# Two-layer graph network on one core: the second normalised tile is split into halves in SBUF and transposed by DMA

## The chip, the core and the metric

The kernel runs on one core of one Trainium2 chip. The metric is device time in microseconds (us) of one execution. The core has a matrix engine (TensorE, PE in the rows; its weight loads are PEld), a vector engine (VectorE, DVE), a scalar engine (ScalarE, ACT), a general engine (GpSimd, POOL), and an engine that here only issues DMAs (SyncE, SP). TensorE reads SBUF and writes PSUM; each engine runs its own instruction stream in order, and they meet at semaphores.

## What is computed

`x` is 3327 x 512 in float32, `adj` 3327 x 3327 in int32 with about 0.24% ones. Cut to what matters:

```python
# layer 0: attention over neighbours, 4 heads of 128
h = relu(layernorm(x))
x = x + attention(h, adj, W, a_self, a_neighs)
# layer 1: mean over at most 64 neighbours
h = relu(layernorm(x))
keep = (adj > 0) & (cumsum(adj > 0, axis=1) <= 64)
mean = (keep @ h) / max(keep.sum(1), 1)
xj = leaky_relu(mean @ W_nb.T + b_nb)
xi = leaky_relu(h @ W_line.T + b_line)
x = x + xi + where(keep.sum(1) > 0, xj, 0)
```

The kernel forms `y = h @ W_nb.T` first and takes the neighbour mean of `y` afterwards. Every float32 operand of a product is split in two float16 parts, high and low, and the product is three matmuls (high by high, high by low, low by high).

## The kernel before

The 3327 nodes are 26 tiles of 128 rows; tile `t = 2i + s` is written `(i, s)`, and `s` is also the number of the buffer of a pair that the tile uses. Four stages follow each other: the first normalisation with the product `h` (stage A), the attention rounds, a stage named `stage_c2` in the code, and the neighbour sums (`stage_d`). The change is in `stage_c2`.

In `stage_c2` each tile goes through these steps:

- SP reloads the tile of `x` (`load_x`), GpSimd adds it to the attention's result (`add_x`).
- VectorE adds the mean for empty rows and takes mean and variance (`x1_variance`); ScalarE takes the root (`std_`), VectorE makes scale and bias (`coefs`), ScalarE writes the normalised tile `hn_c2` in float32 (`relu`).
- TensorE transposes it in four 128 x 128 blocks into a PSUM bank (`transposes`); ScalarE writes the float16 high part of the transposed tile (`hT_high`), VectorE the low part (`hT_low`).
- TensorE makes two products of 12 matmuls each (`products`): first z (with `W_line`), then y (with `W_nb`).
- VectorE adds the bias to z and applies the leaky relu (`leaky_z`, two instructions); GpSimd adds the tile of x (`add_z`); ScalarE stores the sum by DMA (L761) and takes the high part of y (L762), both in `y_high`, which waits for y and for `add_z`; VectorE takes the low part of y (`y_low`).

The order on each engine is written out by hand, one call of `stage_c2(i, s)` after the other. For tile t, VectorE runs x1_variance(t+2), hT_low(t), y_low(t-2), coefs(t+2), leaky_z(t-1). ScalarE runs hT_high(t), y_high(t-2), std_(t+2), relu(t+1). GpSimd runs add_x(t+3), add_z(t-1). TensorE runs transposes(t), products(t-1). Every buffer of a tile exists twice, so tile t waits for the last reader of tile t-2. After the last product `stage_d` starts on TensorE.

Lines: L1134 is the transposes, L1154 to L1156 the matmuls of a product, L649 `hT_high`, L825 `hT_low`, L627 `relu`, L617 `std_`, L1069 `y_low`, L812 and L814 `coefs`, L1077 and L1082 `leaky_z`, L975, L801 and L806 `x1_variance`, L579 `add_x`, L595 `add_z`, L1348 `stage_d`, L416 `load_x`.

Of the kernel before, what the change touches and what calls it, by code (L numbers as in the profile page):

```python
# [50 lines left out]
def gnn_two_layers(nc, x, adj, W, a_self, a_neighs, W_nb, b_nb, W_line, b_line, out):  # L51
# [56 lines left out]
    with ExitStack() as ctx:  # L108
# [72 lines left out]
        T_BANK, Y_BANK, Z_BANK = (2, 5), (3, 7), (4, 6)  # L181
# [158 lines left out]
        s_x1 = sem("x1_done")  # L340
        s_z = sem("z_product_done")
# [16 lines left out]
        def ln_buffers(base, s):  # L358

            if base == 0:  # L360
                return hn_a[:, s, :], hT16_a[:, s, :, :], ps[:, s, :]
            return hn_c2[:, s, :], hT16_c2[:, s, :, :], ps[:, T_BANK[s], :]


# [47 lines left out]
        def _(sp):  # L412
# [86 lines left out]
            def reload(i, s, first, last):  # L499
                if not early(i):  # L500
                    sp.wait_ge(s_xo, i * 2 + s - 1)
                    load_x(i, s, s_x2)

            in_pairs(sp, reload)
# [109 lines left out]
        def _(act):  # L614
# [5 lines left out]
            def relu(i, s, base, src, semaphores):  # L620
# [6 lines left out]
                nc.scalar.activation(by_head(ln_buffers(base, s)[0]), src(i, s), ACT.Relu, bias=nbias[:, s:s + 1],  # L627
# [15 lines left out]
            def hT_high(i, s, base):  # L643
                t = i * 2 + s
                act.wait_ge(s_xT, t + (base + 1))
                if not early(i):
                    act.wait_ge(s_mm if base == 0 else s_yz, t - 1)
                _, hT16, bank = ln_buffers(base, s)
                nc.scalar.activation(hT16[:, 0, :], bank, ACT.Copy, scale=XS).then_inc(s_hi, 1)  # L649
# [6 lines left out]
            def stage_a(i, s, first, last):  # L656
                hT_high(i, s, 0)
# [109 lines left out]

            def stage_c2(i, s, first, last):
                if not early(i):
                    hT_high(i, s, LN_A)  # L770
                if early(i) and s == 1:
                    relu(1, 0, LN_A, x1_src, [(s_xT, LN_A)])
                if not early(i):
                    y_high(i - 1, s)
                if has_nxt2(i):
# [5 lines left out]
            relu(0, 0, LN_A, x1_src, [(s_xT, LN_A)])  # L781
            hT_high(0, 0, LN_A)
# [3 lines left out]
            hT_high(0, 1, LN_A)  # L786
# [8 lines left out]
        def _(dve):  # L795
# [26 lines left out]
            def hT_low(i, s, base):  # L822
                dve.wait_ge(s_hi, i * 2 + s + (base + 1))
                _, hT16, bank = ln_buffers(base, s)
                nc.vector.scalar_tensor_tensor(out=hT16[:, 1, :], in0=bank, scalar=XS, in1=hT16[:, 0, :],  # L825
                                               op0=ALU.mult, op1=ALU.subtract).then_inc(s_lo, 1)

# [11 lines left out]
            def stage_a(i, s, first, last):  # L839
                if not first and not last:  # L840
                    coefs(*nxt(i, s), 0)
                hT_low(i, s, 0)
# [218 lines left out]
            hT_low(0, 0, LN_A)  # L1061
# [23 lines left out]
            def stage_c2(i, s, first, last):  # L1085
                if early(i) and s == 1:
                    hT_low(0, 1, LN_A)
                if has_nxt2(i):
                    x1_variance(i + 1, s)
                if not early(i):  # L1090
# [36 lines left out]
        def _(pe):  # L1127
            def transposes(i, s, base):
                pe.wait_ge(s_hn, i * 2 + s + (base + 1))
                if not early(i):  # L1130
                    pe.wait_ge(s_lo, i * 2 + s + (base - 1))
                hn, _, bank = ln_buffers(base, s)
                for k in range(KT):
                    ins = nc.tensor.transpose(bank[:, k * P:(k + 1) * P], hn[:, k * P:(k + 1) * P], ident[:, :])  # L1134
# [34 lines left out]
            def stage_a(i, s, first, last):  # L1169
                if not first:  # L1170
                    transposes(i, s, 0)
# [15 lines left out]
            transposes(0, 0, 0)  # L1187
# [190 lines left out]
```

## Time and profile before

| | us |
|---|---|
| median of 3 runs | 1122.54 (1122.41 to 1124.09) |
| the profiled execution | 1124.64 |
| its span (first to last instruction) | 1122.8 |
| TensorE busy | 1062.6 (95%) |
| VectorE busy | 715.8 (64%) |
| ScalarE busy | 251.4 (22%) |
| GpSimd busy | 106.5 (9%) |
| `stage_c2`, first product to first matmul of `stage_d` | 672.97 to 823.11 |

The profile is one execution. A row of a timeline gives start, length, engine, line, operation and the tensors written and read, and in brackets how long the engine stood idle before it and on whom it waited. A start is exact to about a hundredth; matmul lengths overlap, so the pace of TensorE is read from the distance of starts. The same holds on the other engines, where an instruction can start while the one before it ends.

### The profile page before, as it was taken

What the parts mean: (1) busy time and instruction counts of PE and PEld (TensorE: products, weight loads), DVE (VectorE), ACT (ScalarE), POOL (GpSimd) and SP (SyncE); (2) the same over time, 40 slices, a digit from 0 to 9 for tenths busy, and PEclk for the clock granted to TensorE, in tenths of its full rate; (3) what the DMA queues carried; (4) which work ended last, traced back from release to release, by engine and by line L of the source; (5) the groups of instructions that cost most, each with busy time, mean ns of one, the idle gap of its engine ahead of it and who ended that gap; (6) DMA issues with size and microseconds to landing.
All of it is one profiled execution on the core that took longest, in us unless ns stands there. A gap on an engine that the chain in (4) does not pass through costs nothing.

```text
span 1122.8 us, 26860 instructions
## 1 busy us (share of the span) xinstructions
PE 1062.6 (95%) x11386; PEld 767.4 (68%) x11386; DVE 715.8 (64%) x956; ACT 251.4 (22%) x509; POOL 106.5 (9%) x97
## 2 busy tenths in 40 slices
PE   7999888699999999999898999999999999999998
PEld 5565688699898989999898984555544444444443
DVE  5787687688888888888687888788622111121212
ACT  6788565410202020100101013333300000000000
POOL 2333000100000000000000004444300000000000
PEclk8999999899999999999999999999999999999999
DMA  7887577600000000000000002222121111111111
GB/s 234 297 286 261 177 251 269 207 1 0 32 0 32 0 31 0 32 0 3 28 1 30 0 30 94 94 93 94 59 73 38 57 38 57 38 57 38 54 40 38
DMA packets 30397, 88.76 MB, mean 79 GB/s; under 512 B 3232, under 2 KB 5392, under 8 KB 30347
## 3 DMA queue, kind: packets, MB, share of 16 engines
q1 hardware_dynamic: 26603, 81.23, 21.6%
q10 hardware_dynamic: 3744, 6.82, 1.6%
q8 instruction: 36, 0.59, 0.2%
q14 instruction: 14, 0.11, 0.0%
HBM read 74.36 MB, written 13.68 MB: 78 GB/s over the span
## 4 chain that ended last, share of the span: by engine, by line
PE 79%; DMA 10%; ACT 4%; DVE 4%; issue 3%; SPq 0%; ACTq 0%; POOL 0%; DVEq 0%
PE ps L1348 26%; PE ps L1240 12%; PE ps L1238 12%; PE ps L1241 11%; DMA slots<-in_adj_dram 9%; PE ps L1155 5%; PE ps L1154 5%; PE ps L1156 5%; ACT slots L707 2%; PE ps L1134 1%; DVE work L909 1%; ACT work L640 1%; ACT aux L640 1%; PE ps L1141 0%; DVE slots L902 0%
## 5 line engine op out<-in xcount | busy, mean ns | idle before, releaser
L909 DVE SCALAR_TENSOR_TENSOR work<-work,words,adjT 128x1664 f32<-128x1664 f32 x208 | 405.4, 1952 | 68.3 <-PE ps L1241 65.9
L1348 PE MATMUL ps<-slots,adjT 128*128 128x512 f16 x1352 | 294.6, 379 | 0.0
L1238 PE MATMUL ps<-slots,work 128*128 (+1 forms) x1352 | 241.7, 221 | 13.6 <-ACT slots L707 9.2
L1238 PE MATMUL ps<-work 128*128 (+1 forms) x1352 | 242.6, 221 | 9.1 <-DVE work L909 8.8
L1348 PEld LDWEIGHTS ps<-slots,adjT 128*128 128x128 fp8e4 x1352 | 130.0, 96 | 164.5
L1240 PE MATMUL ps<-work 128*128 (+1 forms) x1352 | 240.8, 225 | 0.0
L1241 PE MATMUL ps<-work 128*128 (+1 forms) x1352 | 240.2, 220 | 0.0
L1240 PE MATMUL ps<-slots,work 128*128 (+1 forms) x1352 | 240.0, 225 | 0.0
L1241 PE MATMUL ps<-slots,work 128*128 (+1 forms) x1352 | 239.5, 220 | 0.0
L1112 DVE SCALAR_TENSOR_TENSOR work<-ps,rcnt,work 128x512 f32<-128x512 f32 x26 | 19.5, 750 | 232.2 <-PE ps L1348 232.2
L1238 PEld LDWEIGHTS ps<-slots,work 128*128 128x128 bf16 x1352 | 133.1, 98 | 17.6 <-issue 13.0
L1238 PEld LDWEIGHTS ps<-work 128*128 128x128 bf16 x1352 | 133.4, 99 | 12.8 <-issue 9.4
L1241 PEld LDWEIGHTS ps<-work 128*128 128x128 f16 x1352 | 136.0, 101 | 0.0
L1241 PEld LDWEIGHTS ps<-slots,work 128*128 128x128 f16 x1352 | 135.9, 101 | 0.0
L1240 PEld LDWEIGHTS ps<-work 128*128 128x128 bf16 x1352 | 133.5, 99 | 1.8
L1240 PEld LDWEIGHTS ps<-slots,work 128*128 128x128 bf16 x1352 | 133.3, 99 | 1.8
L707 ACT ACTIVATE slots<-ps,den 128x128 f32<-128x128 f32 x95 | 25.4, 402 | 290.2 <-DVE den L953 290.2
L579 POOL TENSOR_TENSOR slots<-work,slots 128x512 f32 (+1 forms) x26 | 30.8, 1185 | 457.0 <-ACT slots L707 390.9
L1154 PE MATMUL ps<-aux,work 128*128 128x512 f16 x156 | 59.4, 381 | 1.5 <-DVE work L825 1.5
L1156 PE MATMUL ps<-aux,work 128*128 128x512 f16 x156 | 59.5, 381 | 0.0
L1155 PE MATMUL ps<-aux,work 128*128 128x512 f16 x156 | 59.4, 381 | 0.0
L640 ACT ACTIVATE aux<-slots 128x1792 uint8<-128x1792 int32 (+1 forms) x26 | 41.4, 1593 | 36.0 <-DMA slots<-in_adj_dram 35.8
(136 smaller groups left out, 1100.7 us busy)
## 6 DMA issues: line engine op xcount, KB each, us to landing
slots<-in_adj_dram SPq DMA_DIRECT2D x25, 896.0 KB, 4.6
slots<-in_adj_dram SPq DMA_DIRECT2D x25, 767.5 KB, 5.4
z_rows<-work ACTq DMA_DIRECT2D x26, 256.0 KB, 2.0
work<-z_rows SPq DMA_DIRECT2D x26, 256.0 KB, 2.7
aux<-in_x_dram SPq DMA_DIRECT2D x25, 256.0 KB, 4.0
work<-in_x_dram SPq DMA_DIRECT2D x25, 256.0 KB, 2.7
out_dram<-work SPq DMA_DIRECT2D x25, 256.0 KB, 2.0
work<-r_rows SPq DMA_DIRECT2D x7, 832.0 KB, 4.2
```

What stands on the lines that cost most here:

```text
L579: nc.gpsimd.tensor_tensor(o, by_head(x_c2[s]), o, ALU.add).then_inc(s_xo, 1)
L640: nc.scalar.activation(dst[:, c0:c1], adj_i[:, c0:c1], ACT.Copy, scale=float(EDGE), accum_out=cnt2[:, ds(i + b * Q, 1), g]).then_inc(s_cas ...
L707: ins = nc.scalar.activation(slots[:, h, c * Q + m, 0:FH], acc(c, m)[:, 0:FH], ACT.Copy, scale=den[:, m:m + 1])
L909: nc.vector.scalar_tensor_tensor(out=Pt[:, s, :], in0=R[:, c, :], scalar=words[:, 1, h, ds(i + s * Q, 1)], in1=adjT[:, ds(i, 1), c * CW:(c ...
L1112: nc.vector.scalar_tensor_tensor(out=dt_[:, s, :], in0=ps[:, s, :], scalar=rcnt[:, ds(L, 1)], in1=bnb, op0=ALU.mult, op1=ALU.add).then_inc ...
L1154: nc.tensor.matmul(dst, x_hi, w_hi, start=(k == 0), stop=False)
L1155: nc.tensor.matmul(dst, x_hi, w_lo, start=False, stop=False)
L1156: return nc.tensor.matmul(dst, x_lo, w_hi, start=False, stop=(k == KT - 1))
L1238: nc.tensor.matmul(acc(c, m), p_hi, high, start=(fst and m % TPB == 0), stop=False, skip_group_check=True)
L1240: nc.tensor.matmul(acc(c, m), p_hi, low, start=False, stop=False, skip_group_check=True)
L1241: ins = nc.tensor.matmul(acc(c, m), p_lo, high, start=False, stop=lst, skip_group_check=True)
L1348: ins = nc.tensor.matmul(ps[:, s, :], edges, y16[:, 0:H, j // 2 + j % 2 * Q, part, :], start=(j == 0 and part == 0), stop=(j == NT - 1 and ...
```

## The change

The order of transposing and splitting is turned round, in `stage_c2` alone. ScalarE (`hn_high`) and VectorE (`hn_low`) split the normalised tile where it lies in SBUF, into one float16 row of 1024 per partition. SP then issues one transposing DMA a tile (`transpose_parts`), SBUF to SBUF, 128 x 1024 in float16, that writes both halves of the transposed tile. TensorE's four transposes a tile and the PSUM banks 2 and 5 for them are gone. `products` waits for the DMA. The DMA waits for `hn_low` and for the y product of the tile two before. On SP the reloads of x, which stood alone, now alternate with the transposes.

```diff
-        T_BANK, Y_BANK, Z_BANK = (2, 5), (3, 7), (4, 6)
+        hn16_c2 = view(work, 2 * CW + 4 * C, 2, 2 * C, dt=F16)
+        Y_BANK, Z_BANK = (3, 7), (4, 6)
 # SP
+            def transpose_parts(i, s):
+                t = i * 2 + s
+                sp.wait_ge(s_lo, LN_A + t + 1)
+                if i:
+                    sp.wait_ge(s_yz, t - 1)
+                sp.dma_start(hT16_c2[:, s, :, :].rearrange("p a (k n) -> p (a k) n", n=P), hn16_c2[:, s, :],
+                             transpose=True).then_inc(s_tr[s], HALVES)
+            for t in range(2, 5):
+                reload(t // 2, t % 2)
+            for t in range(NT):
+                transpose_parts(t // 2, t % 2)
+                if t + 5 < NT:
+                    reload((t + 5) // 2, (t + 5) % 2)
 # ScalarE
+            def hn_high(i, s):
+                act.wait_ge(s_hn, i * 2 + s + (LN_A + 1))
+                if not early(i):
+                    act.wait_ge(s_tr[s], i * HALVES)
+                nc.scalar.activation(hn16_c2[:, s, 0:C], hn_c2[:, s, :], ACT.Copy, scale=XS).then_inc(s_hi, 1)
             def stage_c2(i, s, first, last):
                 if not early(i):
-                    hT_high(i, s, LN_A)
-                if early(i) and s == 1:
-                    relu(1, 0, LN_A, x1_src, [(s_xT, LN_A)])
-                if not early(i):
                     y_high(i - 1, s)
 ...
                 if has_nxt2(i):
                     std_(i + 1, s, LN_A)
                 if not early(i) and not last:
-                    relu(*nxt(i, s), LN_A, x1_src, [(s_xT, LN_A)])
+                    relu(*nxt(i, s), LN_A, x1_src, x1_used)
+                    hn_high(*nxt(i, s))
 # VectorE
+            def hn_low(i, s):
+                dve.wait_ge(s_hi, i * 2 + s + (LN_A + 1))
+                nc.vector.scalar_tensor_tensor(out=hn16_c2[:, s, C:2 * C], in0=hn_c2[:, s, :], scalar=XS,
+                                               in1=hn16_c2[:, s, 0:C], op0=ALU.mult, op1=ALU.subtract).then_inc(s_lo, 1)
             def stage_c2(i, s, first, last):
                 if early(i) and s == 1:
-                    hT_low(0, 1, LN_A)
+                    hn_low(0, 1)
                 if has_nxt2(i):
                     x1_variance(i + 1, s)
-                if not early(i):
-                    hT_low(i, s, LN_A)
                 if not early(i):
                     y_low(i - 1, s)
                 if has_nxt2(i):
                     coefs(i + 1, s, LN_A)
+                if not first and not last:
+                    hn_low(*nxt(i, s))
                 if not first:
                     leaky_z(*prv(i, s))
 # TensorE
             def products(i, s):
                 t = i * 2 + s
-                pe.wait_ge(s_lo, t + (LN_A + 1))
+                pe.wait_ge(s_tr[s], i * HALVES + HALVES)
             def stage_c2(i, s, first, last):
                 if early(i) and s == 1:
-                    products(0, 0)
                     pe.wait_ge(s_ev, 2 * H * OWN)
                     pe.wait_ge(s_evs, 2 * H * SHARED)
-                transposes(i, s, LN_A)
-                if not first and not (early(i) and s == 1):
-                    products(*prv(i, s))
+                products(i, s)
```

How the instructions stand, in program order. VectorE, one tile of `stage_c2` in the middle of the stage, before (from `x1_variance` to `leaky_z`):

```order
L975 SCALAR_TENSOR_TENSOR slots<-hmean,empty,slots 128x4x128
L978 MEMSET spare 128x1
L801 BN_STATS stats<-slots 128x6
L806 BN_AGGR both<-stats 128x2
L825 SCALAR_TENSOR_TENSOR work<-ps,work 128x512
L1069 SCALAR_TENSOR_TENSOR slots<-ps,slots 128x4x128
L812 RECIPROCAL rstd<-std 128x1
L814 SCALAR_TENSOR_TENSOR nbias<-both,rstd 128x1
L1077 SCALAR_TENSOR_TENSOR work<-ps,work 128x512
L1082 SCALAR_TENSOR_TENSOR work<-work 128x512
```

The same tile on VectorE in the changed kernel, where L849 is `hn_low` and L1093 is `y_low`:

```order
L999 SCALAR_TENSOR_TENSOR slots<-hmean,empty,slots 128x4x128
L1002 MEMSET spare 128x1
L821 BN_STATS stats<-slots 128x6
L826 BN_AGGR both<-stats 128x2
L1093 SCALAR_TENSOR_TENSOR slots<-ps,slots 128x4x128
L832 RECIPROCAL rstd<-std 128x1
L834 SCALAR_TENSOR_TENSOR nbias<-both,rstd 128x1
L849 SCALAR_TENSOR_TENSOR work<-work 128x512
L1101 SCALAR_TENSOR_TENSOR work<-ps,work 128x512
L1106 SCALAR_TENSOR_TENSOR work<-work 128x512
```

The low part stood ahead of `y_low` and is now between `coefs` and `leaky_z`; it is that of the next tile.

ScalarE, one tile late in the stage, before (`hT_high`, store and high part of y, root, `relu`):

```order
L649 ACTIVATE work<-ps 128x512
L761 DMA z_rows<-work 128x512
L762 ACTIVATE slots<-ps 128x4x128
L617 ACTIVATE std<-both,eps 128x1
L627 ACTIVATE work<-slots,nbias,rstd 128x512
```

The same on ScalarE in the changed kernel, where L664 is `hn_high`:

```order
L776 DMA z_rows<-work 128x512
L777 ACTIVATE slots<-ps 128x4x128
L627 ACTIVATE std<-both,eps 128x1
L637 ACTIVATE work<-slots,nbias,rstd 128x512
L664 ACTIVATE work<-work 128x512
```

The high part was the first activation of a tile and is now the last, right behind the `relu` that it reads.

## Rows read from the trace of the kernel before

**Rows 1.** Busy time by stretch, `stage_c2` in steady state, then `stage_d`; columns named in the head.

```profile
core 0: us, PE busy (x) PEld busy (x) DVE busy (x) ACT busy (x) POOL busy (x), PEclk, DMA share, GB/s
686.10:823.20 137.10, 137.10 (x683) 68.38 (x681) 103.97 (x229) 48.61 (x93) 59.58 (x47) 1.00 0.24 85
```

**Rows 2.** Timeline of PE across one tile: start, length, engine, line, operation.

```profile
744.91 0.60 PE L1134 MATMUL ps<-ident,work 128*128 128x128 f32 x4
745.35 0.38 PE L1154 MATMUL ps<-aux,work 128*128 128x512 f16 x1
745.57 0.38 PE L1155 MATMUL ps<-aux,work 128*128 128x512 f16 x1
...
750.53 0.60 PE L1134 MATMUL ps<-ident,work 128*128 128x128 f32 x4
```

**Rows 3.** Timeline of DVE, from one `leaky_z` to the next.

```profile
742.53 0.69 DVE L1077 SCALAR_TENSOR_TENSOR work<-ps,work 128x512 f32<-128x512 f32 x1 [0.18 <-PE ps L1156]
743.25 0.69 DVE L1082 SCALAR_TENSOR_TENSOR work<-work 128x512 f32<-128x512 f32 x1
...
746.18 0.69 DVE L825 SCALAR_TENSOR_TENSOR work<-ps,work 128x512 f16<-128x512 f32 x1 [0.63 <-ACT work L649]
747.06 0.69 DVE L1069 SCALAR_TENSOR_TENSOR slots<-ps,slots 128x512 f16<-128x512 f32 x1 [0.18 <-ACT slots L762]
747.66 0.15 DVE L812 RECIPROCAL rstd<-std 128x1 f32<-128x1 f32 x1
747.85 0.16 DVE L814 SCALAR_TENSOR_TENSOR nbias<-both,rstd 128x1 f32<-128x1 f32 x1
748.14 0.69 DVE L1077 SCALAR_TENSOR_TENSOR work<-ps,work 128x512 f32<-128x512 f32 x1
```

**Rows 4.** Timeline of POOL in the same tile.

```profile
744.22 1.43 POOL L595 TENSOR_TENSOR work<-work,slots 128x512 f32<-128x512 f32 x1 [3.04 <-DVE work L1082]
```

**Rows 5.** Timeline of ACT in the same tile.

```profile
745.55 0.60 ACT L649 ACTIVATE work<-ps 128x512 f16<-128x512 f32 x1 [3.30 <-PE ps L1134]
745.96 0.34 ACTq L761 DMA_DIRECT2D z_rows<-work  x1
746.43 0.60 ACT L762 ACTIVATE slots<-ps 128x512 f32 x1 [0.28 <-issue]
746.92 0.28 ACT L617 ACTIVATE std<-both,eps 128x1 f32<-128x1 f32 x1
747.11 0.80 ACT L627 ACTIVATE work<-slots,nbias,rstd 128x512 f32 x1
```

**Rows 6.** One line's instructions: ACT from SBUF to float16 (2048 columns, then 129).

```profile
L668 ACT ACTIVATE work<-work x1: 1893/1893/1893, 7.8 to 7.8; 128x2048 f16<-128x2048 f32 x1
L689 ACT ACTIVATE work<-slots,Kj x52: 388/432/493, 121.3 to 354.2; 128x129 f16<-128x129 f32 x52
```

**Rows 7.** DMA of 665 to 825: queue with packets, MB, share of 16 engines; issues.

```profile
q1 hardware_dynamic: 3758, 6.82, 13.3%
z_rows<-work ACTq DMA_DIRECT2D x26, 256.0 KB, 2.0
work<-in_x_dram SPq DMA_DIRECT2D x24, 256.0 KB, 2.7
```

**Rows 8.** Timeline of DVE at the start of the stage.

```profile
672.23 0.68 DVE L825 SCALAR_TENSOR_TENSOR work<-ps,work 128x512 f16<-128x512 f32 x1
...
679.08 0.18 DVE L806 BATCH_NORM_AGGREGATE both<-stats 128x2 f32<-128x6 f32 x1
...
683.33 0.68 DVE L1077 SCALAR_TENSOR_TENSOR work<-ps,work 128x512 f32<-128x512 f32 x1
```

**Rows 9.** Timeline of PE: first product, second transposes, first matmul of `stage_d`.

```profile
672.97 0.39 PE L1154 MATMUL ps<-aux,work 128*128 128x512 f16 x1 [1.47 <-DVE work L825]
...
681.39 0.66 PE L1134 MATMUL ps<-ident,work 128*128 128x128 f32 x4 [2.11 <-ACT work L627]
```

**Rows 10.** Timeline of PE at the end of the stage.

```profile
823.11 9.09 PE L1348 MATMUL ps<-slots,adjT 128*128 128x512 f16 x41
```

**Rows 11.** Busy time by stretch at the start: first product, gap, second product (columns as in Rows 1).

```profile
673.00:678.30 5.30, 5.30 (x24) 2.23 (x24) 4.83 (x13) 1.08 (x3) 3.24 (x4) 1.00 0.29 103
678.30:682.00 3.70, 1.26 (x10) 1.00 (x10) 2.69 (x10) 1.80 (x4) 1.06 (x1) 1.00 0.46 145
682.00:686.10 4.10, 4.10 (x13) 1.51 (x11) 3.59 (x9) 0.78 (x2) 1.28 (x1) 0.58 0.00 1
```

More of the change, by code:

```diff
@@ L340, in gnn_two_layers @@
         s_x1 = sem("x1_done")
+        s_tr = [sem(f"x1_parts_transposed{s}") for s in range(2)]
         s_z = sem("z_product_done")
@@ L497, in _, with reload @@
                 sp.wait_ge(c_gev, UNITS)
-            def reload(i, s, first, last):
-                if not early(i):
-                    sp.wait_ge(s_xo, i * 2 + s - 1)
-                    load_x(i, s, s_x2)
-            in_pairs(sp, reload)
+            def reload(i, s):
+                sp.wait_ge(s_xo, i * 2 + s - 1)
+                load_x(i, s, s_x2)
+            def transpose_parts(i, s):
[11 more added lines that the diff above has]
+                    reload((t + 5) // 2, (t + 5) % 2)
             sp.wait_ge(s_zt, NT)
@@ L766, in x1_src @@
                 return tile_of(slots, i + s * Q)
+            x1_used = [(s_lo, LN_A)]
             def stage_c2(i, s, first, last):
                 if not early(i):
-                    hT_high(i, s, LN_A)
-                if early(i) and s == 1:
-                    relu(1, 0, LN_A, x1_src, [(s_xT, LN_A)])
-                if not early(i):
                     y_high(i - 1, s)
+                if early(i) and s == 0:
+                    std_(1, 0, LN_A)
+                    return
+                if early(i):
+                    relu(1, 0, LN_A, x1_src, x1_used)
+                    hn_high(1, 0)
                 if has_nxt2(i):
@@ L785, in _ @@
             relu(0, 1, LN_A, x1_src, [])
-            hT_high(0, 1, LN_A)
+            hn_high(0, 1)
             in_pairs(act, stage_c2, peel=2)
@@ L841, in stage_a @@
                     coefs(*nxt(i, s), 0)
-                hT_low(i, s, 0)
+                hT_low(i, s)
                 if not first:
@@ L1060, in _ @@
             normalise(H - 1, 1, 0)
-            hT_low(0, 0, LN_A)
+            hn_low(0, 0)
             normalise(H - 1, 1, 1)
@@ L1127, in _, with transposes @@
         def _(pe):
-            def transposes(i, s, base):
-                pe.wait_ge(s_hn, i * 2 + s + (base + 1))
+            def transposes(i, s):
+                pe.wait_ge(s_hn, i * 2 + s + 1)
                 if not early(i):
-                    pe.wait_ge(s_lo, i * 2 + s + (base - 1))
-                hn, _, bank = ln_buffers(base, s)
+                    pe.wait_ge(s_lo, i * 2 + s - 1)
                 for k in range(KT):
-                    ins = nc.tensor.transpose(bank[:, k * P:(k + 1) * P], hn[:, k * P:(k + 1) * P], ident[:, :])
+                    ins = nc.tensor.transpose(ps[:, s, k * P:(k + 1) * P], hn_a[:, s, k * P:(k + 1) * P], ident[:, :])
                 ins.then_inc(s_xT, 1)
@@ L1170, in stage_a @@
                 if not first:
-                    transposes(i, s, 0)
+                    transposes(i, s)
                     adj_half(*prv(i, s), 0, adj8_a)
@@ L1186, in _ @@
                 ins.then_inc(s_wt0, 1)
-            transposes(0, 0, 0)
+            transposes(0, 0)
             pe.wait_ge(s_atc, 1)
```

32 lines of the change are left out of this document (13 added, 19 removed).

## The prediction

> **What bounds the kernel now.** I read the stretches first: from 686 to 823 us TensorE is busy for all of 137.1 us at a granted clock of 1.00, while VectorE has 104 us, GpSimd 60 and ScalarE 49 [rows 1]. So `stage_c2` looks bound by TensorE alone. The timeline of TensorE gives its pace: four transposes start at 744.91, the product's first matmul at 745.35, the next tile's transposes at 750.53, so a tile is 0.44 us of transposes and 5.18 us for 24 matmuls, 5.62 together [rows 2].
>
> Then I followed the other engines for one tile, since an engine with slack in its sum can still sit in a loop without slack. `leaky_z` starts at 742.53 on VectorE and its second half ends at 743.94 [rows 3]. GpSimd's `add_z` waits for that and runs from 744.22 to 745.65 [rows 4]. ScalarE's store of z waits for GpSimd, is issued at 745.96, and the high part of y behind it in the queue starts at 746.43 [rows 5]. VectorE's `y_low` waits for that, starts at 747.06, `coefs` follows, and the next `leaky_z` starts at 748.14 [rows 3]. That is a closed loop, from one tile's `leaky_z` to the next one's: 748.14 - 742.53 = 5.61 us, with no idle time ahead of its last step. Of the loop a tile ahead of this one, 0.18 us was a wait for the z product [rows 3]. So a second bound of 5.4 to 5.6 us a tile lies right under TensorE's 5.62. The busy shares don't show it, since it passes from engine to engine.
>
> **What the change takes away.** 26 times 0.44 us of transposes on TensorE, 11.4 us, all of it on the path as long as TensorE is the bound. A product then costs 5.18 us.
>
> About this the Trainium skill, "TensorE: Matmul & The Clock Gate", Part 4: PE-mode transpose, gives some 275 ns for a 128 x 128 transpose in a kernel's context. The row has 0.44 us for four of them, 0.11 each, since they overlap; by the page's figure the gain would be 26 x 1.1 = 28.6 us, and the trace doesn't bear that out.
>
> **What it adds to the loop.** The order on VectorE is now y_low, coefs, hn_low of the next tile, leaky_z. Before, hT_low stood ahead of y_low, where VectorE was waiting anyway (0.63 us for ScalarE, then 0.18 [rows 3]). hn_low waits for hn_high, hn_high for relu, and on ScalarE relu stands behind y_high, which waits for `add_z`, which waits for `leaky_z`. So the loop is now leaky_z, add_z, store, y_high, std_, relu, hn_high, hn_low, next leaky_z:
>
> - `leaky_z` start to the start of the high part of y: 746.43 - 742.53 = 3.90 [rows 3, 5]. The part before it doesn't change. I take 3.88, as the parities differ by some hundredths.
> - from there to the start of relu: 747.11 - 746.43 = 0.68; relu itself 0.80 [rows 5].
> - handoff to hn_high on the same engine: not in the trace. A handoff between engines is 0.03 (high part of y ends 747.03, `y_low` starts 747.06 [rows 3, 5]) to 0.31 (GpSimd to the store [rows 4, 5]). I take 0.05, since ScalarE is not issuing a DMA there.
> - hn_high, 512 columns from SBUF to float16: not in the trace. From PSUM it takes 0.60, relu from SBUF 0.80 [rows 5]. The line through 129 columns in 0.43 and 2048 in 1.89 gives 0.72, through the shortest, 0.39, 0.69 [rows 6]; those of 129 take their scale from a tensor as relu does, this one a constant. I take 0.65, bounds 0.60 and 0.80.
> - handoff to hn_low 0.03 (as L649 to L825, 746.15 to 746.18 [rows 3, 5]), and from the start of hn_low to the start of leaky_z 0.61 (as L1069 to L812, 0.60 [rows 3]). hn_low itself should take the same 0.69 as L1082, which reads SBUF as well.
>
> Sum 3.88 + 0.68 + 0.80 + 0.05 + 0.65 + 0.03 + 0.61 = **6.70 us a tile**, bounds 6.6 and 7.1. TensorE needs 5.18 and VectorE no more than before, so the loop becomes the bound, and TensorE waits 1.5 us a tile. The transposes that left TensorE save nothing.
>
> **The DMA.** SP waits for hn_low and issues. The trace has no transposing DMA. Bounds for issue to landing, L: the plain ones of the same 256 KB take 2.0 and 2.7 us [rows 7]. From above: a packet of queue 1 costs 0.133 x 16 x 160 / 3758 = 0.091 us, for at most 2 KB [rows 7]; if the DMA moves 1024 pieces of 256 bytes at this price each, that is 64 x 0.091 = 5.8 us over 16 engines, and with the fixed 2.0 it is 7.8. Neither is nearer, so I take the middle, **4.9**. It lies beside other work: hn_low of tile t+1 is done while TensorE is still at an earlier tile, and the loop does not pass through the DMA. It would only matter by its double buffer: the transpose of t waits for the y product of t-2, so a tile costs at least (L + 0.15 + 5.18) / 2 = 5.1 us, and this passes 6.70 at L = 8.1.
>
> **SP's queue.** Behind each transpose stands the reload of x five tiles on, which waits for add_x of t+3. That GpSimd does right after add_z of t-2, some 4.3 us behind hn_low of t (0.61 + 1.41 + 0.28 + 1.43, then add_x); SP is free again 2 us ahead of the next hn_low. The x tile has more than a period to land. Nothing waits.
>
> **The ends.** Start: bn_aggr of tile 2 ends at 679.26 [rows 8]; std_, coefs, relu and hn_high of tile 2 end near 681.5, but VectorE first has hn_low(1), x1_variance(3) (to 682.2) and coefs(3) behind its own std_ (to 682.9), then hn_low(2) and leaky_z(0) at 683.5, against 683.33 before [rows 8]. The first z product is there in time: hn_low(0) ends at 672.9 [rows 8], the DMA at 678.0, and 12 matmuls take 2.6 us or, at half clock, twice that. From leaky_z(0) to leaky_z(23) are 23 loops: 683.5 + 23 x 6.70 = 837.6, and 0.6 for GpSimd's first three, which lie outside the repeated code and take somewhat longer: 838.2. hn_low(25) ends at about the same moment (838.3), then 0.15 of handoffs, 4.9 for the DMA, 5.2 for the product: `stage_d` starts at 848.5. Before it was 823.11 [rows 10]. **Sum: +25.4 us.** `stage_d` itself doesn't change.
>
> The profiled execution took 1124.64 us, span 1122.8; it becomes 1150.0. It lies 2.1 above the median of 1122.54, so I forecast **1148**.
>
> **Rivals.**
>
> *TensorE stays the bound* (the side opposite to my forecast). If some step of the loop overlapped where I have it in series, so that it took under 5.18, the gain of 11.4 us would be real, less 3.8 for the start: the second product waits for hn_low(1) at 680.6 and the DMA, 685.7, where before it began at 681.9, behind the transposes at 681.39 [rows 9]. That gives 1115. The point from which the kernel is faster at all is a loop of 5.60 us. Against it: the loop before measured 5.61 with nothing but additions made to it. For it: only that I read the waits of one tile. 5%, and 3% for something that lands within 0.2%.
>
> *The transpose is slow.* Over L = 8.1 the double buffer is the bound. At L = 10.4, a third above my upper bound, a tile costs (10.4 + 0.15 + 5.18) / 2 = 7.9: the second product ends near 696, 12 pairs of 15.7 later it is 885, which is +62 and 1184. For it: the trace has no such transfer, and 1024 small pieces may cost more than 0.091 us each. Against it: the queues are only a quarter busy [rows 1]. 14%.
>
> Beside this rival stands the Trainium skill, "VectorE: DVE Perf Modes", The three transpose paths: 1309 ns for one 128 x 128 block by DMA against 390 on TensorE. Eight blocks in a row would be an estimated 10.5 us, that is this rival's case; a page on the same path, "Advanced Engine Details and Errata", X-Bar Transpose (TRN2), calls it as fast as a plain DMA, which would be the lower bound. No run here shows either yet.
>
> *TensorE's clock falls.* TensorE would wait 1.5 us in each 6.7. At the start a gap of 1.47 us was followed by 5.3 us at clock 1.00 [rows 9, 11]; after 2.4 us of idle time in 3.7 us it was 0.58 for 4.1 us, near the lower of its two levels [rows 11]. At that level a product takes some 10.3 us, over the loop's 6.7. If it fell for a third of the stage, that is about 9 tiles at 3.6 us more, 33 us, and 1181. The gap of 1.5 us looks like the first case. 5%.
>
> **Chances.** Loop as forecast 73%, own range 1141 to 1160 (loop 6.6 to 7.1, L 2.0 to 7.8). The range of 80% reaches below to 1139 for a loop a little better than the row sum, and above to 1172 for a DMA a little over 8.1 us and some loss of clock. About 0.2% is what a measurement can tell from no change: faster 5%, same 3%, slower 92%.
>
> **What would show it.** Right: starts of leaky_z some 6.7 us apart; TensorE idle 1.5 us a tile with the DMA or the low part named; ScalarE waiting for GpSimd ahead of the high part of y in every tile; hn_low waiting on hn_high, hn_high right behind relu; `stage_d` starting near 848. Wrong: leaky_z 5.2 apart, or TensorE's starts in pairs with the DMA named each time and over 8 us from issue to landing. The length of hn_high and L are the two terms that I could not read.

## The result and the profile after

The changed kernel takes 1147.88 us (median of 4 runs, 1144.80 to 1151.76) against 1123.32 us (4 runs, 1122.41 to 1124.23): a ratio of 1.022, 95% interval 1.0186 to 1.0255. It is slower by 24.6 us. The forecast was 1148.

The profiled execution took 1146.73 us with a span of 1144.9, 22.1 more than the span before. All of that lies in `stage_c2`. Measured from VectorE's first step after the last attention round (670.84 us before, 670.70 after) to the first matmul of `stage_d`, the stage takes 152.3 us before and 174.5 us after. In the changed kernel the lines have new numbers: L1101 and L1106 are `leaky_z`, L1093 `y_low`, L849 `hn_low`, L777 the high part of y, L776 the store of z, L637 `relu`, L664 `hn_high`, L605 `add_z`, L589 `add_x`, L1177 to L1179 a product's matmuls, L1367 `stage_d`, L506 the transposing DMA, L413 `load_x`.

The chief lines of the page of the changed kernel (busy us, share of the span, instructions):

```profile
PE 1054.7 (92%) x11282; PEld 754.4 (66%) x11282; DVE 716.2 (63%) x956; ACT 252.3 (22%) x509; POOL 106.5 (9%) x97
...
q1 hardware_dynamic: 54059, 88.05, 24.3%
```

TensorE has less work (1054.7 us against 1062.6) in a longer span. Queue 1 carried 27456 packets more than before (26603 before), 1056 a transpose: the 1024 pieces of 256 bytes that the prediction assumed, and 32 of 4 bytes besides.

The stretch from 720 to 800 us, changed kernel (columns as in Rows 1):

```profile
720.00:800.00 80.00, 64.08 (x288) 27.22 (x288) 52.75 (x119) 25.35 (x48) 30.31 (x25) 1.00 0.43 117
```

Now no engine is full: TensorE 80%, VectorE 66%, ScalarE 32%, GpSimd 38%. That is how a bound looks that passes from engine to engine.

VectorE from one `leaky_z` to the next but one, which answers to [rows 3]:

```profile
737.74 0.68 DVE L1101 SCALAR_TENSOR_TENSOR work<-ps,work 128x512 f32<-128x512 f32 x1
...
742.15 0.69 DVE L1093 SCALAR_TENSOR_TENSOR slots<-ps,slots 128x512 f16<-128x512 f32 x1 [1.39 <-ACT slots L777]
...
743.78 0.69 DVE L849 SCALAR_TENSOR_TENSOR work<-work 128x512 f16<-128x512 f32 x1 [0.68 <-ACT work L664]
744.39 0.68 DVE L1101 SCALAR_TENSOR_TENSOR work<-ps,work 128x512 f32<-128x512 f32 x1
745.11 0.69 DVE L1106 SCALAR_TENSOR_TENSOR work<-work 128x512 f32<-128x512 f32 x1
...
750.54 0.69 DVE L849 SCALAR_TENSOR_TENSOR work<-work 128x512 f16<-128x512 f32 x1 [0.68 <-ACT work L664]
751.15 0.68 DVE L1101 SCALAR_TENSOR_TENSOR work<-ps,work 128x512 f32<-128x512 f32 x1
```

`leaky_z` starts at 737.74, 744.39 and 751.15: 6.65 and 6.76, mean 6.71. Over fourteen tiles of the middle it is 6.71 too. GpSimd and ScalarE in the same tile, which answer to [rows 4, 5]:

```profile
746.08 1.43 POOL L605 TENSOR_TENSOR work<-work,slots 128x512 f32<-128x512 f32 x1 [4.10 <-DVE work L1106]
```

```profile
747.82 0.34 ACTq L776 DMA_DIRECT2D z_rows<-work  x1
748.28 0.60 ACT L777 ACTIVATE slots<-ps 128x512 f32 x1 [4.53 <-POOL work L605]
748.78 0.28 ACT L627 ACTIVATE std<-both,eps 128x1 f32<-128x1 f32 x1
748.96 0.80 ACT L637 ACTIVATE work<-slots,nbias,rstd 128x512 f32 x1
749.88 0.63 ACT L664 ACTIVATE work<-work 128x512 f16<-128x512 f32 x1
```

The loop can be read off row by row: `leaky_z` 744.39, `add_z` 746.08, store 747.82, high part of y 748.28, `relu` 748.96, `hn_high` 749.88, `hn_low` 750.54, `leaky_z` 751.15. ScalarE stands idle 4.53 us and then everything that the next tile needs hangs on its burst.

The waits of the stage in the changed kernel (engine and line waiting, on what; us in total, times, longest):

```profile
ACT slots L777 <- POOL work L605: 101.9, 23, 5.5
DVE slots L1093 <- ACT slots L777: 36.5, 25, 2.4
PE ps L1177 <- DMA work<-work: 34.8, 21, 9.4
DVE work L849 <- ACT work L664: 15.2, 23, 0.7
```

The third line says that TensorE waits for the DMA, and so it does, in nearly every tile. But the DMA is only the last link ahead of TensorE; what starts it late is `hn_low`. The experiments below separate the two.

The transposing DMA, its issues in the stage (count, median us from issue to landing), beside the plain reload:

```profile
work<-in_x_dram SPq DMA_DIRECT2D x24, 256.0 KB, 2.8
work<-work SPq DMA_TRANSPOSE x26, 3.0
```

It is almost as quick as a plain transfer of the same size; 1.24 us of the 3.0 is SP's own time for the issue. The 27456 extra packets cost queue 1 some 570 us of engine time (24.3% of 16 times 1144.9 less 21.6% of 16 times 1122.8), an estimated 0.021 us each, a quarter of the 0.091 by which I had bounded them.

### The profile page after: what moved, and what is told of

Read it like the earlier page. It is cut to its first block, busy times and chain, and to the rows that moved or that the text cites. A ratio compares the mean times of both kernels' runs of the same rounds, so it can differ in the third digit from the quotient of the medians.

```text
span 1144.9 us, 26573 instructions
## 1 busy us (share of the span) xinstructions
PE 1054.7 (92%) x11282; PEld 754.4 (66%) x11282; DVE 716.2 (63%) x956; ACT 252.3 (22%) x509; POOL 106.5 (9%) x97
## 3 DMA queue, kind: packets, MB, share of 16 engines
q1 hardware_dynamic: 54059, 88.05, 24.3%
## 4 chain that ended last, share of the span: by engine, by line
PE 68%; DMA 9%; issue 7%; ACT 6%; DVE 5%; POOL 4%; ACTq 1%; SPq 0%; POOLq 0%; DVEq 0%
PE ps L1367 26%; PE ps L1263 13%; PE ps L1261 12%; PE ps L1264 11%; DMA slots<-in_adj_dram 8%; POOL work L605 3%; ACT slots L722 2%; PE ps L1177 1%; PE ps L1178 1%; PE ps L1179 1%; ACT work L637 1%; DVE work L1106 1%; DVE work L1101 1%; DVE work L933 1%; ACT work L664 1%
## 5 line engine op out<-in xcount | busy, mean ns | idle before, releaser
L1367 PE MATMUL ps<-slots,adjT 128*128 128x512 f16 x1352 | 294.6, 379 | 0.0
L1367 PEld LDWEIGHTS ps<-slots,adjT 128*128 128x128 fp8e4 x1352 | 130.0, 96 | 164.5
L1261 PEld LDWEIGHTS ps<-work 128*128 128x128 bf16 x1352 | 133.3, 99 | 12.5 <-issue 9.0
L1177 PE MATMUL ps<-aux,work 128*128 128x512 f16 x156 | 59.8, 383 | 34.8 <-DMA work<-work 34.8
L589 POOL TENSOR_TENSOR slots<-work,slots 128x512 f32 (+1 forms) x26 | 31.0, 1192 | 457.9 <-ACT slots L722 391.8
L1179 PE MATMUL ps<-aux,work 128*128 128x512 f16 x156 | 59.6, 382 | 0.0
L1177 PEld LDWEIGHTS ps<-aux,work 128*128 128x128 f16 x156 | 15.3, 98 | 60.9 <-issue 25.5
```

The costliest lines, as they stand in the source:

```text
L589: nc.gpsimd.tensor_tensor(o, by_head(x_c2[s]), o, ALU.add).then_inc(s_xo, 1)
L1177: nc.tensor.matmul(dst, x_hi, w_hi, start=(k == 0), stop=False)
L1179: return nc.tensor.matmul(dst, x_lo, w_hi, start=False, stop=(k == KT - 1))
L1261: nc.tensor.matmul(acc(c, m), p_hi, high, start=(fst and m % TPB == 0), stop=False, skip_group_check=True)
L1367: ins = nc.tensor.matmul(ps[:, s, :], edges, y16[:, 0:H, j // 2 + j % 2 * Q, part, :], start=(j == 0 and part == 0), stop=(j == NT - 1 and ...
```

## The experiments

The before kernel ran beside each group on its chip: 1124.7 us for the first and third group, 1124.9 for the second. "Stage" is the span from the end of the attention to `stage_d` as above, "tile" the mean distance of `leaky_z` starts over fourteen tiles of the middle, both of the profiled execution. The changed kernel itself is set against the runs of the kernel before in the section on the result.

| kernel | tile, us | stage, us | median, us | ratio to before (95%) |
|---|---|---|---|---|
| before | 5.62 | 152.3 | | |
| changed | 6.71 | 174.5 | 1147.9 | 1.022 (1.019 to 1.026) |
| leaky_z before the low part | 5.32 | 145.8 | 1117.5 | 0.994 (0.992 to 0.997) |
| leaky_z before y_low | 5.90 | 158.3 | 1132.0 | 1.007 (1.005 to 1.008) |
| before, low part late | 5.95 | 159.0 | 1131.0 | 1.006 (1.004 to 1.007) |
| transpose 1.7 us later | 6.72 | 178.3 | 1151.8 | 1.024 (1.022 to 1.026) |
| all orders moved | 5.18 | 144.1 | 1115.6 | 0.993 (0.991 to 0.994) |
| leaky_z before the low part, first transpose first | 5.33 | 145.6 | 1117.0 | 0.995 (0.993 to 0.997) |
| GpSimd writes only | 5.18 | 144.5 | 1120.6 | 0.996 (0.994 to 0.997) |
| changed, first transpose first | 6.71 | 174.1 | 1146.2 | 1.019 (1.017 to 1.021) |
| one buffer | 11.94 | 311.6 | 1284.5 | 1.142 (1.139 to 1.145) |
| high part twice | 7.19 | 186.4 | 1158.3 | 1.030 (1.027 to 1.032) |
| high part twice, all orders moved | 5.18 | 144.5 | 1115.9 | 0.993 (0.990 to 0.995) |

(The 5.62 of the kernel before is TensorE's, [rows 2]; its `leaky_z` starts are 5.1 to 5.6 apart in the first ten tiles and 5.62 from there on.)

**Is it the loop or the DMA?** My theory is the loop through four engines. The rival is that TensorE can't be fed through a DMA. The first experiment leaves the DMA alone and swaps two calls on VectorE:

```diff
                 if has_nxt2(i):
                     coefs(i + 1, s, LN_A)
-                if not first and not last:
-                    hn_low(*nxt(i, s))
                 if not first:
                     leaky_z(*prv(i, s))
+                if not first and not last:
+                    hn_low(*nxt(i, s))
```

> The changed kernel with one swap on VectorE: leaky_z now stands ahead of the low part (y_low, coefs, leaky_z, low part). Loop theory: the low part, and with it std_, relu and the high part, drop out of the loop; it is then leaky_z, add_z, y_high, y_low, coefs, some 5.4 to 5.6 us a tile in place of 6.7, stage_d starts near 819 and the kernel takes 1116 to 1122 us. Rival, that TensorE is held by the transposing DMA itself: the period stays near 6.7 and the time near 1147, since the DMA is issued no earlier.

Measured: 5.32 us a tile, 1117.5 us. The swap of two neighbouring calls gives back the 24 us and 6 more; the rival predicted 1147 and falls. The changed kernel with its DMA is faster than the kernel before, once `leaky_z` doesn't wait for the low part. What bounds this version is no longer a loop: from 720 to 800 us VectorE is busy for 77.8 of 80 us and waits for ScalarE in hardly any tile, so the 5.32 is VectorE's own sum, part of it the long operations explained under the miss below.

**The same placing without any DMA.** In the kernel before, the low part moves behind `coefs`, nothing else:

```diff
-                if not early(i):
-                    hT_low(i, s, LN_A)
                 if not early(i):
                     y_low(i - 1, s)
                 if has_nxt2(i):
                     coefs(i + 1, s, LN_A)
+                if not early(i):
+                    hT_low(i, s, LN_A)
```

> The kernel before (TensorE transposes, no transposing DMA) with only the place of the low part on VectorE changed: from ahead of y_low to between coefs and leaky_z. Loop theory: 0.61 us are added to the loop of 5.4 to 5.6, so 6.0 to 6.2 us a tile in place of 5.62, and 1131 to 1137 us. Rival, that only TensorE's work counts there: 1122.5, no change.

Measured: 5.95 us a tile, a little under the 6.0 to 6.2 expected, and 1131.0 us, at the quick end of the range. From `leaky_z` to `leaky_z` in its trace:

```profile
743.17 0.68 DVE L1077 SCALAR_TENSOR_TENSOR work<-ps,work 128x512 f32<-128x512 f32 x1
...
747.60 0.69 DVE L1069 SCALAR_TENSOR_TENSOR slots<-ps,slots 128x512 f16<-128x512 f32 x1 [1.41 <-ACT slots L762]
...
748.47 0.69 DVE L825 SCALAR_TENSOR_TENSOR work<-ps,work 128x512 f16<-128x512 f32 x1
749.07 0.68 DVE L1077 SCALAR_TENSOR_TENSOR work<-ps,work 128x512 f32<-128x512 f32 x1
```

`y_low` waits and the low part adds 0.60 behind it. 5.95 less 0.60 puts the unaltered loop at 5.35, so part of the 5.61 that I had read as the loop before was a wait for the z product that left no idle time in the rows. The trace of the kernel before shows the same twice over. First, in [rows 3] `leaky_z` (748.14) starts 0.29 us behind the start of L814 (747.85), where elsewhere it is 0.08: the other 0.21 is the wait. Second, early in the stage the first `leaky_z` comes late, the z products lie ready, and `leaky_z` runs at the pace of the loop alone:

```profile
709.73 0.16 DVE L814 SCALAR_TENSOR_TENSOR nbias<-both,rstd 128x1 f32<-128x1 f32 x1
709.81 0.69 DVE L1077 SCALAR_TENSOR_TENSOR work<-ps,work 128x512 f32<-128x512 f32 x1
...
715.22 0.69 DVE L1077 SCALAR_TENSOR_TENSOR work<-ps,work 128x512 f32<-128x512 f32 x1
...
720.53 0.68 DVE L1077 SCALAR_TENSOR_TENSOR work<-ps,work 128x512 f32<-128x512 f32 x1
```

These are 5.41 and 5.31 apart, mean 5.36; from 731 us on TensorE's 5.62 holds. The placing alone costs some 6 us. The rest of the 24 comes from the chain through `std_`, `relu` and `hn_high`, which only the new order of splitting and transposing makes.

**More time in the loop, in an engine that is mostly idle.** One more copy on ScalarE ahead of the high part. It reads the same tile and goes to an unused PSUM bank:

```diff
+                if not early(i):
+                    nc.scalar.activation(ps[:, (2, 5)[s], :], hn_c2[:, s, :], ACT.Copy, scale=XS)
                 nc.scalar.activation(hn16_c2[:, s, 0:C], hn_c2[:, s, :], ACT.Copy, scale=XS).then_inc(s_hi, 1)
```

> The changed kernel with one more copy on ScalarE ahead of the high part (the same input, written to a PSUM bank that is free; nothing reads it), 0.5 to 0.6 us. Loop theory: ScalarE is only a quarter busy in this stretch, yet every tile gets 0.5 to 0.6 us longer (7.2 to 7.3 us), 12 to 14 us in all: 1159 to 1163 us. Rival, that ScalarE's idle time takes it: 1148.

Measured: 7.19 us a tile against 6.71, 1158.3 us, stage 186.4 against 174.5, +11.9, which is 24 times 0.5. The median is 0.7 us below the lower end of what I expected. The extra copy starts 0.54 us ahead of the high part:

```profile
746.70 0.60 ACT L665 ACTIVATE ps<-work 128x512 f32<-128x512 f32 x1
747.24 0.61 ACT L666 ACTIVATE work<-work 128x512 f16<-128x512 f32 x1
```

ScalarE was idle for two thirds of the stage, and yet each tile got longer by 0.48 us, nearly that distance. The same copy where the loop is gone (the kernel with all orders moved, below):

> The same extra copy in the kernel with all orders moved (5.18 us a tile, 1115.6 us). Loop theory: ScalarE's step is in no loop of one tile there, so it is hidden: 1114 to 1118 us. If it cost as much as in the changed kernel, 1127 to 1130.

Measured: 1115.9 us against 1115.6, and 5.18 us a tile as without the copy, though ScalarE is busy for 41.5 of 80 us in place of 35.7. This pair shows the loop as directly as a trace allows.

**A later DMA.** One DMA of 512 bytes, and a wait for it, ahead of each transpose:

```diff
                 sp.wait_ge(s_lo, LN_A + t + 1)
+                for n in range(1):
+                    sp.dma_start(trip[:, 0:1], eps[:, 0:1]).then_inc(s_dm, HALVES)
+                    sp.wait_ge(s_dm, (t * 1 + n + 1) * HALVES)
                 if i:
                     sp.wait_ge(s_yz, t - 1)
```

> The changed kernel with one small DMA of 512 bytes and a wait for it on SP ahead of every transposing DMA, so that each transposed tile is there some 2 us later. Loop theory: the DMA lies outside the loop and only the last tile's 2 us show (and perhaps 2 us at the start): 1148 to 1152. Rival, DMA: every tile gets later by 1 to 2 us, 1173 to 1200.

Measured: 6.72 us a tile, 1151.8 us. In the middle a transpose is issued 1.7 us behind the start of the small DMA, and no tile gets longer. Of the 3.8 us in the stage 1.9 are at the start (the first `leaky_z` comes 15.6 us after the attention, against 13.7), 1.9 at the end.

**One buffer.** The transpose of a tile waits for the y product of the tile just before:

```diff
-                if i:
-                    sp.wait_ge(s_yz, t - 1)
+                if t:
+                    sp.wait_ge(s_yz, t)
```

> The changed kernel where the transposing DMA of a tile waits for the y product of the tile just before, not of the one before that, so that the DMA can't overlap a product. Then the DMA's 3.1 us and the product's 5.18 stand in series, 8.3 us a tile against 6.7, and the time is some 23 x 1.6 = 37 us above the changed kernel's 1148: 1182 to 1190. If the DMA were already in series with TensorE in the changed kernel, nothing would change: 1148.

Measured: 1284.5 us. The sign is right and the size four times off. TensorE's first matmuls of two tiles, and the stretch in the middle:

```profile
751.54 0.61 PE L1177 MATMUL ps<-aux,work 128*128 128x512 f16 x1 [4.40 <-DMA work<-work]
762.90 0.61 PE L1177 MATMUL ps<-aux,work 128*128 128x512 f16 x1 [4.40 <-DMA work<-work]
```

```profile
720.00:800.00 80.00, 48.95 (x160) 18.24 (x159) 31.12 (x70) 14.78 (x28) 17.98 (x14) 0.80 0.28 69
```

Two things were left out of my sum. After an idle time of 4.4 us the granted clock is at its lower level, 1.2 GHz: matmuls start 0.43 us apart for 7 to 12 of the 24, then 0.22 apart again; the mean is 0.80. And the DMA took 4.3 us from issue to landing, not 3.0. In this run the store of z is issued at 759.29 and the reload at 759.86, right behind the transpose at 758.58, where the changed kernel has them 3.3 and 4.2 us behind it. They are slower too (store 3.4 us against 2.0, reload 4.0 against 2.8), and the DMA engines are busy for 67 to 72% of the time between issue and landing against 45% there. Three transfers at once would fit this; no run separates it, so the cause is open. With the clock's share this gives products of 6.8 to 7.9 us and 11.4 to 12.5 us a tile. So this is the third rival of the prediction, at a gap of 4.4 us; at the gap of 1.2 to 1.5 us a tile that the changed kernel has, the clock stayed at 1.00. The run shows that the second buffer hides the DMA in the changed kernel.

**The start.** On SP, the first transpose stood behind the reload of tile 4, which waits for `add_x`. Here it stands ahead:

```diff
-            for t in range(2, 5):
+            for t in range(2, 4):
                 reload(t // 2, t % 2)
             for t in range(NT):
                 transpose_parts(t // 2, t % 2)
-                if t + 5 < NT:
-                    reload((t + 5) // 2, (t + 5) % 2)
+                if t + 4 < NT:
+                    reload((t + 4) // 2, (t + 4) % 2)
```

> The changed kernel itself, with only SP's order changed: the first transpose ahead of the reload of tile 4, reloads four tiles ahead. Loop theory: the period stays 6.7 us; the first leaky_z waited 0.83 us for TensorE, so only 0.8 us are gained, and 1146 to 1148 us are measured. Rival, that SP's queue is what delays the transposes all along: 1125 to 1140 us.

Measured: 1146.2 us, first `leaky_z` 13.2 us after the attention against 13.7, the tile unchanged at 6.71. The same in the kernel with `leaky_z` ahead of the low part:

> The run with leaky_z ahead of the low part (5.33 us a tile, 1117.5 us), and on SP the first transpose ahead of the reload of tile 4. If the 2.5 us that the first transpose stood behind that reload count, the first leaky_z comes 1 to 2.5 us earlier and the time is 1115 to 1117; if the start is set by VectorE, 1117.5 stays.

Measured: 1117.0 us against 1117.5. Both differences are inside the spread of the runs; by the stage they are 0.4 and 0.2 us. The order does not clear the queue: the first transpose still stands behind the reload of tile 3, which waits for the `add_x` before, and is issued 1.4 us after `hn_low` ends, in place of 2.6. TensorE's first product starts 7.3 us after the attention and not 9.3. Even so the first `leaky_z` gains only 0.5, for it now has no idle time ahead of it: VectorE sets the moment. So this order is worth less than half a microsecond here, and with VectorE setting the moment a still earlier transpose should bring no more.

**A miss: leaky_z still earlier.** If ahead of the low part is good, ahead of `y_low` should cut the loop altogether:

```diff
+                if not first:
+                    leaky_z(*prv(i, s))
                 if not early(i):
                     y_low(i - 1, s)
                 if has_nxt2(i):
                     coefs(i + 1, s, LN_A)
                 if not first and not last:
                     hn_low(*nxt(i, s))
-                if not first:
-                    leaky_z(*prv(i, s))
```

> The changed kernel with leaky_z moved further up on VectorE, ahead of y_low (leaky_z, y_low, coefs, low part). Loop theory: no loop of one tile is left, TensorE is the bound again with 5.18 us a tile and no transposes, stage_d starts near 815 and the kernel takes 1113 to 1116 us, below the kernel before. Rival, DMA: 6.7 us a tile and 1147.

Measured: 5.90 us a tile, 1132.0 us, slower than the kernel before. The loop is gone, but from 720 to 800 us VectorE is busy for 78.0 of 80 us. Two of its operations have grown, L834 (128 x 1, 0.16 us elsewhere) and L999 (0.75 elsewhere):

```profile
741.87 0.69 DVE L1093 SCALAR_TENSOR_TENSOR slots<-ps,slots 128x512 f16<-128x512 f32 x1
742.47 0.15 DVE L832 RECIPROCAL rstd<-std 128x1 f32<-128x1 f32 x1
742.65 0.75 DVE L834 SCALAR_TENSOR_TENSOR nbias<-both,rstd 128x1 f32<-128x1 f32 x1
743.33 0.68 DVE L849 SCALAR_TENSOR_TENSOR work<-work 128x512 f16<-128x512 f32 x1
743.93 1.67 DVE L999 SCALAR_TENSOR_TENSOR slots<-hmean,empty,slots 128x512 f32<-128x512 f32 x1
```

and GpSimd at the same time:

```profile
742.21 1.18 POOL L605 TENSOR_TENSOR work<-work,slots 128x512 f32<-128x512 f32 x1 [3.06 <-DVE work L1106]
743.35 1.70 POOL L589 TENSOR_TENSOR slots<-work,slots 128x512 f32 x1
```

L834 ends at 743.40, when GpSimd's L605 ends (743.39). L999, with two tensors in SBUF, starts inside L589 and ends 0.55 us after it (743.35 + 1.70 = 745.05 against 745.60). L1093, which reads one tensor from PSUM, and L832, with one input, run beside GpSimd at their usual length. The Trainium skill, "SBUF — State Buffer", SBUF: two separate sides, says that VectorE and GpSimd share a pair of ports as an exclusive lock, taken for the whole instruction, on VectorE's side also by an instruction with two SBUF inputs, though only against a GpSimd instruction that reads SBUF. The rows agree to within some tenths of a microsecond: L834 ends with L605 and not its own 0.16 us later, and L999 ends 0.55 and not 0.75 us behind L589; GpSimd's spans are rough. It works both ways: L849 starts at 743.33, just ahead of L589 (743.35), and it is L589 that grows, to 1.70 us. In the kernel before, L975 started at 743.86, 0.36 us ahead of GpSimd's `add_z`, so the wait fell on GpSimd instead: its addition took 1.43 us [rows 4] against the 1.18 here.

To test this, GpSimd's two additions in this same kernel (`leaky_z` ahead of `y_low`) became fills with a constant, and GpSimd's code was unrolled; the additions of x and z are left out of the result:

```diff
-                nc.gpsimd.tensor_tensor(o, by_head(x_c2[s]), o, ALU.add).then_inc(s_xo, 1)
+                nc.gpsimd.memset(o, 0.5).then_inc(s_xo, 1)
...
-                nc.gpsimd.tensor_tensor(by_head(zo[:, s, :]), by_head(zl[:, s, :]), tile_of(slots, i + s * Q),
-                                        ALU.add).then_inc(s_zo, 1)
+                nc.gpsimd.memset(zo[:, s, :], 0.5).then_inc(s_zo, 1)
...
-            in_pairs(pool, stage_c2, peel=2)
+            unrolled(stage_c2)
```

> The run with leaky_z ahead of y_low (5.90 us a tile, 1132 us), where GpSimd's two additions a tile are replaced by fills with a constant: the additions of x and of z are left out, the waits and signals stay. Port theory: VectorE's operations with two tensors in SBUF wait for GpSimd's reads, so L999 falls from 1.67 to 0.75 us and L834 from 0.75 to 0.16, and the tile takes 5.2 to 5.4 us, 1115 to 1121 us. Rival, that these two are long for another reason (their place behind ScalarE's signals): 1.67 and 0.75 stay, and 1128 to 1132 us.

Measured: 5.18 us a tile, 1120.6 us, the stage 144.5. In this profiled run the attention ends at 676.03 us, 2 to 7 us later than in the others, in code that isn't altered; so the tile and the stage tell here, and the median doesn't. VectorE in the stage:

```profile
742.58 0.16 DVE L833 SCALAR_TENSOR_TENSOR nbias<-both,rstd 128x1 f32<-128x1 f32 x1
742.66 0.68 DVE L848 SCALAR_TENSOR_TENSOR work<-work 128x512 f16<-128x512 f32 x1
743.26 0.75 DVE L998 SCALAR_TENSOR_TENSOR slots<-hmean,empty,slots 128x512 f32<-128x512 f32 x1
```

0.16 and 0.75, though a fill of 128 x 512 on GpSimd (0.53 us, from 741.93 and 742.40) ran beside the first. The fills are also shorter than the additions, so this shows that GpSimd's additions are the cause, and not how much of it is their reading and how much their length.

**The version that beats both.** From the third tile on, VectorE runs `leaky_z`, `x1_variance`, `hn_low`, `y_low`, `coefs`; ScalarE runs `relu` and `hn_high` ahead of `y_high` and `std_` last; SP as above. `x1_variance` then stands right behind `leaky_z`, ahead of GpSimd's addition:

```diff
 # VectorE
...
+                leaky_z(*prv(i, s))
                 if has_nxt2(i):
                     x1_variance(i + 1, s)
-                if not early(i):
-                    y_low(i - 1, s)
+                if not last:
+                    hn_low(*nxt(i, s))
+                y_low(i - 1, s)
                 if has_nxt2(i):
                     coefs(i + 1, s, LN_A)
-                if not first and not last:
-                    hn_low(*nxt(i, s))
-                if not first:
-                    leaky_z(*prv(i, s))
 # ScalarE
-                if not early(i):
-                    y_high(i - 1, s)
-                if has_nxt2(i):
-                    std_(i + 1, s, LN_A)
                 if not early(i) and not last:
                     relu(*nxt(i, s), LN_A, x1_src, x1_used)
                     hn_high(*nxt(i, s))
+                if not early(i):
+                    y_high(i - 1, s)
+                if has_nxt2(i):
+                    std_(i + 1, s, LN_A)
```

> The changed kernel with the waits taken out of each other's way: VectorE runs leaky_z, x1_variance, low part, y_low, coefs; ScalarE runs relu and the high part ahead of y_high; on SP the first transpose stands ahead of the reload that waits for add_x (reloads four tiles ahead, not five). Loop theory: no loop of one tile is left, and the two-input operations of VectorE that start inside a GpSimd addition (0.9 us each in the run with leaky_z ahead of y_low) start before it, but for one; so TensorE or VectorE is the bound at 5.2 to 5.3 us a tile, 1112 to 1117 us. Rival, that TensorE can't be fed by DMA at its own pace: 5.6 and more, over 1122.

Measured: 5.18 us a tile, 1115.6 us (6 runs), 0.9925 of before (0.9907 to 0.9943). The stretch from 720 to 800:

```profile
720.00:800.00 80.00, 80.00 (x372) 36.28 (x371) 70.80 (x156) 35.67 (x62) 44.58 (x30) 1.00 0.55 146
```

TensorE is full again, at the 5.18 us of its 24 matmuls. The stage is 144.1 us against 152.3, 8.2 less. The transposes taken away are worth 11.4; the other 3.2 go back at the start, where TensorE's first product now waits for a DMA:

```profile
677.18 0.59 PE L1182 MATMUL ps<-aux,work 128*128 128x512 f16 x1 [7.18 <-DMA work<-work]
```

Behind this idle time of 7.18 us the granted clock is at its lower level, 0.50 from 677.18 to 681.80: eleven matmuls start 0.43 us apart, and the product takes 7.4 us in place of 5.18. So what the start gives back is not the wait alone: 2.2 us of it are the clock, where the kernel before lost some 1.7 to it, in its second product [rows 11].

## Why the prediction was right, and where it was off

**What bounds the kernel before.** Right in kind: a second bound lay right under TensorE. Its size was read a little too high. The run with the low part moved puts it at 5.35, the first tiles of the kernel before at 5.36, rather than 5.4 to 5.6; the last step into `leaky_z` at 748.14 [rows 3] held a wait for the z product of some 0.2 us.

**The loop after, 6.70 us.** Measured 6.71. By terms: `leaky_z` to the high part of y 3.89 and 3.78 in two tiles (3.88 forecast), to `relu` 0.68 (0.68), `relu` 0.80 (0.80), the handoff to `hn_high` 0.12 (0.05), `hn_high` 0.63 (0.65), handoff 0.03 (0.03), `hn_low` to `leaky_z` 0.61 (0.61). The unknown copy of 512 columns fell inside its bounds and near the value taken.

**The transposes that left TensorE.** Right that they saved nothing here, and that 0.44 us a tile were there to be had: `stage_c2` with all orders moved runs at 5.18. Of the 11.4 us in all, 8.2 were got in the end.

**The DMA, 4.9 us.** This term was mis-sized: 3.0 from issue to landing in the median, and at the last tile 3.1 from the end of `hn_low` to TensorE. Only the first transpose took near the forecast time, 4.6 from its issue to TensorE. The row to go by was the plain transfer's 2.7; pricing a piece of 256 bytes like one of 2 KB was four times too much. It cost 1.8 us in the sum, at the last tile. The rival of a slow transpose (L of 10.4) is ruled out. The Trainium skill, "Advanced Engine Details and Errata", X-Bar Transpose (TRN2), calls such a DMA as fast as a plain one, and the trace agrees (3.0 against 2.8). By the 1309 ns for one block of the Trainium skill, "VectorE: DVE Perf Modes", The three transpose paths, eight blocks in a row would be an estimated 10.5 us, and this doesn't happen.

**SP's queue, "nothing waits".** This step failed, at the start. The first transpose was ready at 672.8 and issued at 675.43, behind the reload of tile 4:

```profile
670.13 5.26 SPq L413 DMA_DIRECT2D work<-in_x_dram  x3
675.43 1.33 SPq L506 DMA_TRANSPOSE work<-work  x1
```

I had worked the queue out for the middle of the stage and not for its first tile. In the middle it held, with less to spare than I had reckoned: the reload is issued at 748.68, 4.9 us behind `hn_low` (4.3 in the prediction), and SP is free 1.5 us ahead of the next `hn_low` (2 in the prediction). TensorE's first product came at 680.05 and not at 678.0. Its granted clock was at the lower level then, after 9.38 us of idle time, so that the 12 matmuls of z took 4.1 us and not 2.6 (0.62 in the stretch from 680.0 to 684.2). So the first `leaky_z` came at 684.39, behind 0.83 us of waiting for z, and not at 683.5. The prediction took this moment as set by VectorE alone. VectorE was ready at 683.56, and by an estimate from these rows, z would have been there by then with either the queue's delay or the clock's alone. The experiment on the order gives less than half a microsecond back.

**The ends.** `stage_d` started at 845.17, 3.3 us earlier than the 848.5 of the sum. The first `leaky_z` was 0.9 late. The 23 loops took 152.4 us and not 154.7, since at the ends of the stage a tile takes less: 6.4 for the first two and for two near the end, and 5.7 for the last of the 23, where there is no `std_` and GpSimd's addition takes 1.18. From the last of them to `stage_d` it was 8.4 and not 10.3, the DMA's 1.8. So the profiled execution came out at 1146.73 against my 1150.0. The median then agreed with 1148 because this profile lies 1.2 below its median, where the profile before lay 1.3 above the median of its four runs. The agreement to a tenth is chance, that of the loop is not.

**The rivals.** *TensorE stays the bound*: no, for the reason given. *TensorE's clock falls*: not at gaps of 1.5 us (1.00 from 684 to 845). It was low behind the 9.38 us before the first product, which the prediction had allowed for only in a half-sentence, and behind every gap of 4.4 us in the run with one buffer.

## What to carry to other kernels

Before moving work off the fullest engine, close the loops: start at one instruction, follow who waits for it through all the engines until the same instruction of the next tile, and add up. A loop just under the bound takes the whole gain away if the change puts a step into it, and what matters is then where in each engine's order the step stands: here two neighbouring calls on VectorE decided between 24 us lost and 6 us gained. An engine that is two thirds idle can be in the loop, and there nearly all of what it does longer is added to every tile: 0.48 of 0.54 us here.

## What I had not expected of the hardware

- VectorE's operations with two inputs in SBUF wait out GpSimd's additions, down to one of 128 x 1, which took 0.75 us in place of 0.16. VectorE then shows as busy, not idle, so the page's shares hide it.
- A transposing DMA of 128 x 1024 in float16 from SBUF to SBUF takes 3.0 us and moves 1024 pieces at an estimated 0.021 us of engine time each; SP spends 1.24 us on its issue, against 0.33 for a plain one.
- In the run with one buffer, with a store and a reload issued right behind it, the same DMA took 4.3 us. Why is open.
- At gaps of 4.4 us in a period of 12 the clock of TensorE was at its lower level for 7 to 12 of the 24 matmuls that followed; at gaps of 1.2 to 1.5 in 6.7 it stayed at the upper one. A single gap of 7.2 or 9.4 us at the start of the stage was followed by the lower level too.
